# Loading the rows of the later batches with 32x32 blocks exchanged, and turning them on VectorE instead of TensorE

**Trace summary.** How to read it: one execution, slowest core, us unless ns; L and a number is a source line. 1 busy time by engine, 2 the same in 40 slices (tenths; PEclk the granted TensorE clock), 3 DMA queues, 4 the chain that set the end, 5 groups by cost and what they waited for, 6 DMA issues and landing times. The chain is left out here.

```text
span 960.1 us, 18113 instructions
## 1 busy us (share of the span) xinstructions
PE 880.7 (92%) x5163; PEld 766.5 (80%) x5164; DVE 702.7 (73%) x1364; ACT 319.7 (33%) x866; POOL 488.8 (51%) x347
## 2 busy tenths in 40 slices
PE   4699899489999999999999999999878999899777
PEld 2378677489999999999999999999856787677566
DVE  6933983588778878778888777888738846883892
ACT  4325662421222221222221222221235634561582
POOL 2504770093670841919329192810007765776675
PEclk9899999799999999999999999999979999999988
DMA  9212556364361551645416354411041126114211
GB/s 341 99 44 100 209 198 246 87 201 117 104 175 43 146 150 44 173 113 155 133 44 188 109 168 111 139 44 44 22 136 51 45 77 187 35 30 135 84 45 66
DMA packets 118575, 111.34 MB, mean 116 GB/s; under 512 B 86608, under 2 KB 91728, under 8 KB 118544
## 3 DMA queue, kind: packets, MB, share of 16 engines
q1 hardware_dynamic: 22128, 64.52, 20.0%
q10 hardware_dynamic: 89136, 22.56, 10.6%
q0 software_dynamic: 7280, 23.86, 7.4%
HBM read 81.03 MB, written 29.88 MB: 116 GB/s over the span
## 5 line engine op out<-in xcount | busy, mean ns | idle before, releaser
L1325 DVE STREAM_TRANSPOSE banks<-act 32x224 f32<-32x224 f32 x624 | 263.9, 423 | 11.4
L86 PE MATMUL bank<-whi,xTh 128*128 x624 | 215.7, 346 | 14.4 <-DVE xTl L1315 12.3
L88 PE MATMUL bank<-whi,xTl 128*128 x624 | 216.0, 346 | 0.0
L87 PE MATMUL bank<-wlo,xTh 128*128 x624 | 214.6, 344 | 0.0
L1082 POOL CAST whi<-shared 128x1536 fp32r<-128x1536 f32 (+2 forms) x49 | 67.5, 1377 | 207.9 <-PE bank L1193 160.2
L1089 POOL TENSOR_TENSOR wlo<-shared,whi 128x1536 fp32r<-128x1536 f32 (+1 forms) x42 | 151.2, 3600 | 3.4
L86 PEld LDWEIGHTS bank<-whi,xTh 128*128 128x128 f32 x624 | 118.2, 189 | 17.2 <-issue 15.6
L87 PEld LDWEIGHTS bank<-wlo,xTh 128*128 128x128 f32 x624 | 118.2, 189 | 2.3
L88 PEld LDWEIGHTS bank<-whi,xTl 128*128 128x128 f32 x624 | 117.9, 189 | 0.3
L86 PE MATMUL bank<-whi,aTh 128*128 x234 | 92.5, 395 | 7.4 <-DVE aTh L1334 7.4
L1239 ACT ACTIVATE aTh<-banks 128x896 fp32r<-128x896 f32 x39 | 35.9, 919 | 177.8 <-DVE banks L1325 177.8
(11 more groups left out here) (277 smaller groups left out, 1627.1 us busy)
## 6 DMA issues: line engine op xcount, KB each, us to landing
shared<-in_experts SPq DMA_DIRECT2D x28, 768.0 KB, 4.4
shared<-in_experts SPq DMA_DIRECT2D x14, 832.0 KB, 4.5
xrow<-dispatched_rows ACTq DMA_DIRECT2D x156, 64.0 KB, 2.7
expert_rows<-ysb ACTq DMA_DIRECT2D x39, 256.0 KB, 2.1
xb<-in_x SPq DMA_DIRECT2D x4, 1024.0 KB, 8.3
first_raw<-in_experts SPq DMA_DIRECT2D x4, 768.0 KB, 8.5
res<-in_x SPq DMA_DIRECT2D x12, 256.0 KB, 4.8
out<-res SPq DMA_DIRECT2D x12, 256.0 KB, 2.3
```

Of the source, the lines that this page charges most:

```text
L86: nc.tensor.matmul(out, hi, rhi, start=first, stop=False)
L87: nc.tensor.matmul(out, hi, rlo, start=False, stop=False)
L88: return nc.tensor.matmul(out, lo, rhi, start=False, stop=last)
L1325: last = v.transpose(aT[32 * j:32 * (j + 1), :, 32 * i:32 * (i + 1)], act[32 * i:32 * (i + 1), :].rearrange("p (c f) -> p c f", c=AC) [:, ...
```

**Starting point.**

| | before |
|---|---|
| time, median of 3 runs | 960.77 us (958.92 to 961.47) |
| profiled execution: own time, span | 961.68 us, 960.1 us |
| mean granted TensorE clock | 0.974 of full speed |
| TensorE matmul busy, whole span | 880.7 us (92%) |
| VectorE busy, whole span | 702.7 us (73%) |
| ScalarE busy, whole span | 319.7 us (33%) |
| TensorE busy, 706 to 755 us | 42.97 of 49.00 us |
| VectorE busy, 706 to 755 us | 33.81 of 49.00 us |
| ScalarE busy, 706 to 755 us | 25.71 of 49.00 us |

**Task.**

```python
xn = layernorm(x)                                   # 4 x 512 x 512
q, k, v = split(conv1d(xn, conv_w, taps=3, 'SAME') + conv_b, 3)   # 128 features each
qh, kh, vh = q @ wq + bq, k @ wk + bk, v @ wv + bv  # 16 heads of 64
p = softmax(causal(qh * 64**-0.5 @ kh.T))           # blocks of 128 tokens
att = ((p @ vh) @ wo + bo) @ proj_w + proj_b
out = x + att + top2_of_8_experts(xn)               # w2(silu(w1 x) * (w3 x))
```

**Patch.** The four transposes of a tile on TensorE are taken out. Each tile is loaded by four DMAs of 32 partitions each in place of one, with runs of 32 floats, so that the 32x32 blocks land in exchanged places. One VectorE transpose (which turns each 32x32 block in place) writes the tile into the same PSUM bank as before. VectorE makes the low part of a tile one turn later than its transpose, the last one after all q/k projections.

```diff
@@ pe_proj
             last.then_inc(self.proj_done, 1)
-            if between and not self.first and r < 2 * HP and r % 4 == 3:
-                between(r // 4)
@@ dve_proj
             if between and c % 2 == 1:
                 between(c // 2)
+        if between and not self.first:
+            between(TPB)
@@ back, tensor
-            def transpose_x(b, n):
-                pe.wait_ge(xs_loaded[n % 2], (b * (TPB // 2) + (n // 2 + 1)) * 16)
-                A.pe_transpose_x(pe, b * TPB + n, n, xs[:, n % 2, :], RING)
...
-                A.pe_proj(pe, b, (lambda n: transpose_x(b, n)) if more else None,
+                A.pe_proj(pe, b, more,
@@ back, scalar
-                rows = xn_d[bass.ds((b + 2) * LEN + n * P, P), :]
-                a.dma_start(xs[:, n % 2, :], rows).then_inc(xs_loaded[n % 2], 16)
+                rows = xn_d[bass.ds((b + 2) * LEN + n * P, P), :].rearrange("(i t) (c j e) -> j t c i e", i=4, j=4, c=DC)
+                for j in range(4):
+                    a.dma_start(xs[32 * j:32 * (j + 1), n % 2, :].rearrange("t (c i e) -> t c i e", c=DC, i=4), rows[j])\
+                        .then_inc(xs_loaded[n % 2], 16)
@@ back, vector
+            def next_x(b, n):
+                if n < TPB:
+                    d.wait_ge(xs_loaded[n % 2], (b * (TPB // 2) + (n // 2 + 1)) * (4 * 16))
+                    if n >= 2:
+                        d.wait_ge(A.x_lo, b * TPB + (n - 1))
+                    v.transpose(banks[RING[n % 2]][:], xs[:, n % 2, :]).then_inc(A.xs_T, 1)
+                if n:
+                    A.dve_lo_x(d, b * TPB + n - 1, n - 1, RING)
+
             def body(b, more):
-                A.dve_proj(d, b, (lambda n: A.dve_lo_x(d, b * TPB + n, n, RING)) if more else None)
+                A.dve_proj(d, b, (lambda n: next_x(b, n)) if more else None)
```

**Forecast.** TensorE, back to back in the q/k projections of two last-stage batches, was taken as the bound. Terms 5.5 + 5.6 + 2.8 - 4.8 gave about +9 us, or 970 us, with 965 to 975 in 8 cases of 10.

**Outcome.** Change in run time: +2.2%.

The kernel after the change takes 981.34 us, median of 4 runs (979.38 to 985.27); before it takes 961.12 us in the runs beside them. The ratio is 1.0219, with a 95% interval of 1.0178 to 1.026. The change costs 20.2 us, more than twice the 9 us that were forecast.

The account below looks back on a forecast made before the run.

Parts of the forecast that it names:

- The direction and the mechanism: Last stage, q/k projections of two batches: issues on ScalarE's queue delay q copies, TensorE waits; about +9 us, slower 0.86.
- The step that failed first: Start of each batch: eight issues take about 5.6 us, at 0.70 us each, delaying the bank's next projection 2.5 and 3 us.
- The later waits: After the high parts of tiles 0 and 1: four more issues (2.8 us) stall TensorE 1.4 us each, 2.8 us a batch.
- The end of the projections: Ahead of the first v copy: last turn, high part and last low part in sequence add about 1.4 us a batch.
- The saving: TensorE in two batches: four groups of transposes go from each, at most 0.60 us a group, at most 4.8 us in all.
- The strongest way to the other side: Queue issues while ScalarE computes, banks cover delays, only the transposes count: 956 us; faster by over 0.3% given 0.06.

**Why the prediction was right in its direction and wrong in its size.**

**The main cause.** Each tile of rows now comes by four DMAs, all issued by ScalarE, and ScalarE also has to empty every bank that a q projection fills. Eight issues stand ahead of a batch's first q copy. In the profiled execution they took 9.67 us in the first batch and 6.80 us in the second, where two had taken 1.27 and 0.88 us, and TensorE stood idle for 8.30 and 5.10 us. Two runs show it. With the plain load put back, and all else of the change kept, the kernel took 959.31 us against 959.74 us before (ratio 0.9995). With the same four-part loads issued by SyncE, and the second batch's first tiles loaded earlier, it took 965.14 us against the same 959.74 us, so 5.4 us are left of the changed kernel's 20.2 (981.34 against 961.12 us). The load is needed for the loss but is not all of it: with the four-part load and TensorE still turning the tiles, the kernel took 973.92 us, 14.2 us over before. The other 6 us come only where the load and VectorE's turns stand together. The Trainium skill, Perfetto Trace Analysis, section "Optimizing DMA Performance", counts a queue solid with DMA slices as a bound of its own, apart from the moving of data. By that rule ScalarE's queue bounds the start of each batch; the trace agrees, with 9.67 us of issues in a row.

**The direction and the mechanism were right.** The forecast was 970 us, 9 us slower. It said that issues on ScalarE's queue would delay the q copies and that TensorE would wait for their banks. Both happened.

**The step that failed first** was "the eight issues ahead of a batch's projections then take about 5.6 us", with a delay of 2.5 and 3 us at the projection that takes the first q bank again. It priced an issue by three loads of the experts' stage, 0.70 us each. In the first batch here SyncE was loading weights and residual rows at the same time, and single issues grew to 2.33 us. With SyncE's loads held back, the same eight took 5.90 us, so it is this overlap that stretched them. In the second batch the eight took 6.80 us. That batch also had less room: before the change, its first q copy ended 1.06 us ahead of the projection that takes the bank again, and in the first batch 1.67 us ahead. From a batch's first projection to the fifth, the first batch took 11.34 us where it had taken 4.57, and the second 8.28 where it had taken 3.35. That is 6.8 and 4.9 us, 11.7 us in all, where 5.5 were forecast.

**A term was missing:** the clock. The forecast took TensorE's passes at one speed throughout. Behind the four waits of 1.84 us and more the granted clock fell to 0.50 to 0.58 in four stretches of 4 to 6 us, the 1.2 GHz level, where TensorE's passes start 0.43 us apart in place of 0.23. That is about seven to twelve passes a stretch, 0.2 us each, or 7 us in the profile after, an estimate from its rows. With extra matmul passes in the first wait and in a later one, three of the four stretches went back to 1.00, and the two batches together took 8.1 us less in the profile, though only 3 us less by the medians, with overlapping intervals. That the slow passes are there is shown in the profile; what they are worth in the timed runs is not settled. The Trainium skill, TensorE: Matmul & The Clock Gate, section "Loop structure matters more than you think", says that TensorE goes cold when long waits for DMA stand between its matmuls. Here the waits were for q copies held up by DMA issues, and the trace agrees, with 0.54 behind the wait of 8.30 us.

**The later waits were forecast a little too long.** Four more issues after each of the first two tiles were to cost 2.8 us a batch, 1.4 us each. TensorE waited 0.38 and 1.84 us in the first batch and 2.48 us in the second, 4.7 us in all where 5.6 were forecast.

**The end of the projections was right.** The last turn and the last low part were to add 1.4 us ahead of the first v copy. This copy came 2.90 us after the first v projection, where it had come 1.53 us after it. From the first v projection on, the two batches took 1.1 and 1.7 us longer than before, 2.7 us in all where 2.8 were forecast.

**The saving was overstated.** Four transposes were priced at their busy time of 0.60 us as an upper bound. Before, the projection behind such a group started only 0.36 us after the group did (717.40 us):

```profile
717.76 0.48 PE L86 MATMUL bank<-second_qkvh,last_pw 128*128 128x512 f32 x1
```

Seven of the eight groups put TensorE off by 0.36 us each. The third of the first batch, which also waited 0.68 us for its tile, did so by 1.22 us. That is 3.7 us in all, not 4.8. With the plain load and VectorE's turns, saving and cost cancel: ratio 0.9995 (0.9981 to 1.001).

**The terms together.** The 11.7 us up to the fifth projection have two of the eight groups in them already. With 4.7 us of later waits, about 7 us of low clock and 2.7 us behind the first v projection, less 3.0 us for the other six groups, they make about 23 us, and the two batches grew by 23.6 us.

**The strongest way to the other side** was that the queue would issue while ScalarE computes and the banks would cover the delay, at 956 us. Of a single plain issue that is true: before, the one at 714.95 us ran beside the activation of 714.80 us.

```profile
714.80 0.60 ACT L332 ACTIVATE b_xTh<-banks 128x512 fp32r<-128x512 f32 x1 [0.45 <-PE banks L327]
...
714.95 0.34 ACTq L1504 DMA_DIRECT2D xs<-xn_rows  x1
```

Of the four groups of four long ones, one hid in the same way (from 814.29 us in the second batch); the other three overran the activation. The eight ahead of the first activation had nothing to hide behind.

**What stays open.** With SyncE issuing the same loads, 5.4 us remain. In the profile the first batch is the longer one, by 6.1 us, and VectorE waited 7.1 us there for the third tile. SyncE came to that tile some 3.5 us after its buffer was free, and the data was there 8.7 us after the first of its issues. Whether the small pieces or the loads beside them made it so slow was not tried. It is also open why the eight issues of the second batch took 6.80 us in the changed kernel and 5.85 us in two of the others, and what share of the loss the low clock has.

**What to carry to other kernels.**

Count the DMA issues of a load on the engine that issues them, not only its bytes: here, eight issues of 0.6 to 2.3 us ahead of the first copy kept an engine from emptying PSUM banks, and TensorE stood still for 5 to 8 us. Price a transpose between back-to-back matmuls by how far it puts off the next matmul (0.36 us for four of 128x128 here), not by its busy time (0.60 us). When a wait on TensorE is forecast, ask too what the clock does behind it: here it fell to half behind four waits of 1.84 to 8.30 us.

**What the runs showed of the hardware.**

- The time of one issue of the same 64 KB load depends on what else loads: 0.59 us as a rule, up to 2.33 us while SyncE's loads of weights and rows were under way. Eight took 9.67 us beside those loads and 5.90 us without them.
- The engine that issues can matter though the DMA engines move the same pieces. The Trainium skill, DMA: Bandwidth & Descriptors, section "Issuing engines are not separate DMA queues", says that issuing from several engines saves only the sequencer's time, which is usually small beside the transfer. Here that time was what counted: moving the issues from ScalarE to SyncE took the kernel from 981.34 to 965.14 us, or from 20.2 to 5.4 us over the kernel before in the runs beside each.
- A split wait went without a fall of the clock. With the four-part load and TensorE's transposes, the second batch's wait was split into 1.88 and 1.61 us, and the granted clock stayed at 1.00; one wait of 5.10 us had 0.50 behind it. That the splitting did it is not shown: elsewhere in the changed kernel a wait of 1.84 us had 0.57 behind it.
